# Statistics and additions between VectorE's taps, and VectorE's small results in PSUM, in the feed-forward of a transformer layer

### Which function is being tuned?

```python
def bit_linear(x, w):
    xq = x + jax.lax.stop_gradient(act_quant(x) - x)
    wq = w + jax.lax.stop_gradient(weight_quant(w) - w)
    return jnp.einsum('bsd,hd->bsh', xq, wq)
...
    h = bit_linear(x, w1)                       # 1024 -> 4096
    h = depthwise_conv1d(h.transpose(0, 2, 1), conv_w, conv_b)
    h = h.transpose(0, 2, 1)
    h = jax.nn.silu(h)
    return bit_linear(h, w2)                    # 4096 -> 1024
...
x = L0_attn_x                                   # 8 x 2048 x 1024
x = x + _L0_attn_ref(_layernorm(x, axis=-1), ...)
x = x + _L0_ffn_ref(_layernorm(x, axis=-1), ...)
```

### What was edited?

The next tokens' statistics move half a group forward and are cut into pieces: moments, largest and smallest value of one tile of 128 tokens each stand in a step of their own, between the first and the second tap; so do the output's additions. Batch 1's statistics move to the end of the attention. Rounding moves behind the running maximum. VectorE's own results (`amx`, most of the columns of the statistics' chain, the copy of the identity) lie in a PSUM bank, `psD`, which is made free by letting the transposes' bank `psTb` and `psNb` be one bank, with waits that keep their uses apart. A fourth buffer for loaded tokens is added, and the engines' steps for rounding and transposing the next tokens move with the statistics.

```diff
-        x1t = sb("x1t", [128, 3 * D], F32, esB)
-        amx = sb("amx", [128, GRP], F32, esB)
+        x1t = sb("x1t", [128, 4 * D], F32, esB)
         amf = sb("amf", [128, 2 * GRP], F32, esB)
         dg = sb("dg", [128, GRP], F32, esB)
         onesq = sb("onesq", [128, 128], F32, esB)
         x1g = sb("x1g", [128, 2 * D], F32, esB)
-        psTb = ps("psTb", [128, 1024], BF16, esB)
+
+        esT = ExitStack()
+        psTb = ps("psTb", [128, 1024], BF16, esT)
+        esT.close()
         psNb = ps("psNb", [128, 512], F32, esB)
+
+        psD = ps("psD", [128, 512], F32, esB)
...
+        def pcol(i, k, n):
+
+
+            if i < 2:
+                return lcol(i, k, n)
+            at = 384 + 48 * (i % 2) + 3 * k
+            return psD[:, at:at + n]
...
+        TAKEN = (1, 3)
...
-                if st >= 8:
-                    e.wait_ge(a_xqf, st - 2)
-                e.dma_start(out=x1t[:, (st % 3) * D:(st % 3 + 1) * D],
+                if st >= 9:
+                    e.wait_ge(a_xqf, st - 3)
+                e.dma_start(out=x1t[:, (st % 4) * D:(st % 4 + 1) * D],
                             in_=x1scr[128 * st:128 * (st + 1), :]
-                            ).then_inc(d_x1t[st % 3], 16)
+                            ).then_inc(d_x1t[st % 4], 16)
...
-                    if b == 4 and G < 7:
+                    if b == TAKEN[G > 0] + 1 and G < 7:
                         place_xqs(2 * G + 3)
-                    if b == 5 and G < 6:
+                    if b == TAKEN[G > 0] + 2 and G < 6:
                         place_xqs(2 * G + 4)
...
                 e.wait_ge(g_xqs, st + 1)
+                if st >= 5:
+
+                    e.wait_ge(a_srow, (st - 3) // 2)
...
+                e.wait_ge(a_xqT, min(2 * g + 5, NT))
...
+                    if s == 35:
+                        rstd2(1)
...
-                    if b == 2 and G < 7:
+                    if b == 1 and 1 <= G < 7:
                         rstd2(G + 1)
-                    if b == 3 and G < 7:
+                    if b == TAKEN[G > 0] and G < 7:
                         round_xq(G + 1, 0)
-                    if b == 4 and G < 6:
+                    if b == TAKEN[G > 0] + 1 and G < 6:
                         round_xq(G + 1, 1)
...
-            def stats(i, j):
-                st = batch(i)[j]
-                mv = lnc[:, 48 * (i % 2) + 2 * j:48 * (i % 2) + 2 * j + 2]
-                xs = tokens(e, st)
+            def moments2(i, j):
+                xs = tokens(e, batch(i)[j])
                 e.bn_stats(bn6b[:, 12 * j:12 * j + 6], xs[:, 0:512])
                 done(e.bn_stats(bn6b[:, 12 * j + 6:12 * j + 12], xs[:, 512:1024]))
-                e.tensor_reduce(lcol(i, 2, 3)[:, j:j + 1], xs, AX.X, ALU.max)
-                settled()
-                e.bn_aggr(mv, bn6b[:, 12 * j:12 * j + 12])
-                done(e.tensor_reduce(lcol(i, 3, 3)[:, j:j + 1], xs, AX.X,
+                settled()
+                mv = lnc[:, 48 * (i % 2) + 2 * j:48 * (i % 2) + 2 * j + 2]
+                done(e.bn_aggr(mv, bn6b[:, 12 * j:12 * j + 12]))
+
+            def largest(i, j):
+                xs = tokens(e, batch(i)[j])
+                done(e.tensor_reduce(pcol(i, 2, 3)[:, j:j + 1], xs, AX.X,
+                                     ALU.max))
+
+            def smallest(i, j):
+                xs = tokens(e, batch(i)[j])
+                done(e.tensor_reduce(pcol(i, 3, 3)[:, j:j + 1], xs, AX.X,
                                      ALU.max, negate=True))
 
             def mean_of(i, n):
                 return lnc[:, at:at + 2 * n].rearrange(
                     "p (n k) -> p n k", k=2)[:, :, 1]
 
-            def spread(i):
-
+            def variance(i):
                 n = len(batch(i))
                 settled()
                 e.tensor_scalar_add(lcol(i, 4, n), var_of(i, n),
                                     1e-5).then_inc(v_eps2, 1)
-                e.tensor_tensor(lcol(i, 12, n), lcol(i, 2, n), mean_of(i, n),
+
+            def factors(i):
+
+                n = len(batch(i))
+                settled()
+                e.tensor_tensor(pcol(i, 12, n), pcol(i, 2, n), mean_of(i, n),
                                 ALU.subtract)
-                done(e.tensor_tensor(lcol(i, 13, n), lcol(i, 3, n),
+                done(e.tensor_tensor(lcol(i, 13, n), pcol(i, 3, n),
                                      mean_of(i, n), ALU.add))
                 settled()
-                done(e.tensor_tensor(lcol(i, 7, n), lcol(i, 12, n),
+                done(e.tensor_tensor(pcol(i, 7, n), pcol(i, 12, n),
                                      lcol(i, 13, n), ALU.max))
-
-            def factors(i):
-                n = len(batch(i))
                 settled()
                 e.wait_ge(a_rstd2, i + 1)
-                done(e.tensor_tensor(lcol(i, 14, n), lcol(i, 7, n),
+                done(e.tensor_tensor(pcol(i, 14, n), pcol(i, 7, n),
                                      lcol(i, 6, n), ALU.mult))
                 settled()
-                done(e.tensor_scalar_max(lcol(i, 14, n), lcol(i, 14, n), 1e-5))
-                settled()
-                e.reciprocal(lcol(i, 12, n), lcol(i, 14, n))
-                done(e.tensor_scalar(lcol(i, 10, n), lcol(i, 14, n), 1.0 / 127.0,
-                                     smalls[:, 9:10], ALU.mult, ALU.mult))
-                settled()
-                done(e.scalar_tensor_tensor(lcol(i, 8, n), lcol(i, 12, n), 127.0,
+                done(e.tensor_scalar_max(pcol(i, 14, n), pcol(i, 14, n), 1e-5))
+                settled()
+                e.reciprocal(pcol(i, 12, n), pcol(i, 14, n))
+                done(e.tensor_scalar(pcol(i, 15, n), pcol(i, 14, n),
+                                     1.0 / 127.0, smalls[:, 9:10], ALU.mult,
+                                     ALU.mult))
+                settled()
+                e.tensor_copy(lcol(i, 10, n), pcol(i, 15, n))
+                done(e.scalar_tensor_tensor(lcol(i, 8, n), pcol(i, 12, n), 127.0,
                                             lcol(i, 6, n), ALU.mult, ALU.mult))
                 settled()
-                done(e.scalar_tensor_tensor(lcol(i, 13, n), mean_of(i, n), -1.0,
+                e.tensor_scalar_mul(lcol(i, 11, n), pcol(i, 15, n), -1536.0)
+                done(e.scalar_tensor_tensor(pcol(i, 13, n), mean_of(i, n), -1.0,
                                             lcol(i, 8, n), ALU.mult, ALU.mult))
                 settled()
-                e.tensor_scalar_add(lcol(i, 9, n), lcol(i, 13, n), 1536.0)
-                e.tensor_scalar_mul(lcol(i, 11, n), lcol(i, 10, n),
-                                    -1536.0).then_inc(v_lnc, 1)
+                e.tensor_scalar_add(lcol(i, 9, n), pcol(i, 13, n),
+                                    1536.0).then_inc(v_lnc, 1)
 
             e.memset(smalls[:, 7:8], 1536.0)
             moments(0)
                         norm_product(2 * hp + 2)
                     if s == 31:
                         place_bias(2 * hp + 2)
-                if hp == NP - 1 and s in (9, 12, 16):
-                    stats(0, s // 4 - 2)
-                if hp == NP - 1 and s == 16:
-                    spread(0)
-                if hp == NP - 1 and s == 21:
-                    factors(0)
+                if hp == NP - 1:
+                    if s in (12, 14, 17):
+                        moments2(0, (12, 14, 17).index(s))
+                        largest(0, (12, 14, 17).index(s))
+                        smallest(0, (12, 14, 17).index(s))
+                    if s == 17:
+                        variance(0)
+                    if s == 21:
+                        factors(0)
+                    if s in (29, 31):
+                        moments2(1, (s - 29) // 2)
+                        largest(1, (s - 29) // 2)
+                        smallest(1, (s - 29) // 2)
+                    if s == 31:
+                        variance(1)
+                    if s == 36:
+                        factors(1)
                 if slot in STEPS:
                     weight_step(6 + STEPS.index(slot))
                 if (hp, s) in ((2, 8), (4, 8)):
             attention_over(e)
             e.wait_ge(d_conv, 32)
 
-            def taps(q):
-                for j in range(4):
+            def taps(q, js):
+                for j in js:
                     hh = 4 * (q % 8) + j
                     sl = hs_quad(q)[:, GRP * j:GRP * (j + 1)]
                     e.wait_ge(a_tB, 4 * q + j + 1)
                                     ).then_inc(v_max, 1)
                 else:
                     e.wait_ge(v_max, q)
-                    done(e.tensor_reduce(amx[:], rows, AX.X, ALU.max,
+                    done(e.tensor_reduce(psD[:, 0:GRP], rows, AX.X, ALU.max,
                                          apply_absolute_value=True))
                     settled()
-                    e.tensor_tensor(top, top, amx[:], ALU.max
+                    e.tensor_tensor(top, psD[:, 0:GRP], top, ALU.max
                                     ).then_inc(v_max, 1)
 
```

(107 more changed lines are left out.)

### Where does the old version spend its time?

The page is one execution under the profiler, slowest core; times in us unless marked ns, Lnnn a source line. Parts: engine busy times, 40 slices in busy tenths (PEclk is TensorE's granted clock), DMA queues, the critical chain, the costliest instruction groups (busy, mean ns, idle before and its releaser), DMA issues.

```text
span 1046.5 us, 24048 instructions; the slowest of 8 cores (1037.0 to 1046.5 us)
## 1 busy us (share of the span) xinstructions
PE 903.7 (86%) x7442; PEld 546.6 (52%) x7508; DVE 760.5 (73%) x1189; ACT 709.2 (68%) x1116; POOL 629.9 (60%) x832
## 2 busy tenths in 40 slices
PE   1999898898878888977776588989999899999898
PEld 1454454454445454544564465656566566666433
DVE  2677566566686877772769799797988979888531
ACT  3553898888767787869797777667577666766200
POOL 2221756646455545422454968959598696979580
PEclk9999999999999999988888899999999999999899
DMA  8943757667576666674773222324333243332111
GB/s 267 326 143 117 251 172 243 210 211 213 178 221 210 222 213 206 214 250 161 218 235 115 98 79 67 143 97 159 105 113 127 80 127 102 121 122 82 41 52 69
DMA packets 38892, 166.94 MB, mean 160 GB/s; under 512 B 4977, under 2 KB 5106, under 8 KB 30066
## 3 DMA queue, kind: packets, MB, share of 16 engines
q1 hardware_dynamic: 34354, 148.62, 43.8%
q0 software_dynamic: 4416, 16.78, 4.6%
HBM read 140.22 MB, written 25.17 MB: 158 GB/s over the span
## 4 chain that ended last, share of the span: by engine, by line
PE 41%; DVE 17%; issue 12%; POOL 10%; ACT 9%; DMA 9%; SPq 1%; DVEq 1%; POOLq 0%; ACTq 0%
PE psO L912 11%; PE psM L894 11%; POOL hs L633 6%; DMA t1scr<-t8s 5%; PE psV L675 5%; PE psQK L700 4%; PE psS L758 3%; ACT PT L1055 3%; DVE hs L1439 3%; PE psPV L786 3%; DVE t1s L1274 2%; ACT hs L1106 2%; DMA t2scr<-t8s 2%; DVE amx L1458 2%; ACT tb L1110 2%
## 5 line engine op out<-in xcount | busy, mean ns | idle before, releaser
L1055 ACT ACTIVATE PT<-psS,nbias 128x1024 bf16<-128x1024 f32 (+1 forms) x320 | 300.9, 987 | 70.2 <-PE psS L758 34.5
L894 PE MATMUL psM<-xqT,w1b 128*128 128x258 bf16 x2048 | 250.7, 283 | 37.3 <-DVE hs L1439 37.1
L624 POOL TENSOR_TENSOR hs<-hs,tb 128x256 f32<-128x256 f32 x256 | 200.1, 811 | 97.8 <-DVE hs L1439 93.1
L894 PEld LDWEIGHTS psM<-xqT,w1b 128*128 128x128 fp8e4 x2048 | 204.4, 101 | 84.7 <-issue 46.8
L1106 ACT ACTIVATE hs<-psM,convb_s,convw_s 128x256 f32<-128x256 f32 x256 | 145.8, 569 | 92.1 <-PE psM L894 82.9
L633 POOL TENSOR_TENSOR hs<-hs,srow 128x256 f32<-128x256 f32 x256 | 190.1, 775 | 11.4 <-ACT srow L1124 11.4
L786 PEld LDWEIGHTS psPV<-vaug,PT 128*128 128x128 bf16 x2176 | 95.2, 100 | 62.7 <-issue 40.5
L786 PE MATMUL psPV<-vaug,PT 128*128 128x65 bf16 x2176 | 113.5, 198 | 14.4 <-DVE ctx L1255 13.0
L700 PE MATMUL psQK<-ln1T,wqkb 128*128 128x512 bf16 x429 | 116.2, 389 | 7.8 <-issue 3.8
L1110 ACT ACTIVATE tb<-psM,convw_s 128x256 f32<-128x256 f32 x256 | 121.1, 473 | 0.0
L1439 DVE SCALAR_TENSOR_TENSOR hs<-psM,convw_s,hs 128x256 f32<-128x256 f32 x256 | 108.2, 474 | 12.2 <-ACT tb L1110 11.7
(11 more groups left out here) (131 smaller groups left out, 1101.3 us busy)
## 6 DMA issues: line engine op xcount, KB each, us to landing
wbuf<-w1q SPq DMA_DIRECT2D x32, 1024.0 KB, 6.6
wbuf<-w2p SPq DMA_DIRECT2D x32, 1024.0 KB, 6.6
w1b<-t1scr SPq DMA_DIRECT2D x64, 512.0 KB, 3.4
x<-x SPq DMA_DIRECT2D x16, 512.0 KB, 16.3
wqkst<-wqk POOLq DMA_DIRECT2D x16, 512.0 KB, 7.0
x1scr<-x POOLq DMA_DIRECT2D x4, 2048.0 KB, 8.9
x1g<-x1scr SPq DMA_DIRECT2D x16, 512.0 KB, 4.3
out<-x1g SPq DMA_DIRECT2D x16, 512.0 KB, 2.6
```

The source lines that it names most:

```text
L624: e.tensor_tensor(hs_quad(q)[:, part], hs_quad(q)[:, part], tb_quad(q)[:, part], ALU.add).then_inc(g_add, 1)
L894: inst = e.matmul(psM[j][:, 0:GRP + 2], w1b[:, at:at + 128], xqT[:, x0:x0 + GRP + 2], start=(kc == 0), stop=(kc == 7))
L1055: e.activation(out=pt_unit(u).rearrange("p (h w) -> p h w", w=512)[:, :, 128 * j:512], in_=psS[u % 2][:].rearrange("p (h w) -> p h w", w=512)[
```

### How long did it take before?

| what | value |
|---|---|
| time, median of 3 executions | 1048.83 us (1047.77 to 1049.27) |
| the profiled execution's own time | 1048.06 us |
| its span, slowest core | 1046.5 us (cores 1037.0 to 1046.5) |
| busy over the span: TensorE, VectorE, ScalarE, GpSimd | 86%, 73%, 68%, 60% |
| tap of VectorE, L1439, from 600 us on | 196 seen, mean 473 ns |
| running maximum of VectorE: reduce L1458, combine L1461 | mean 1937 ns, 799 ns |
| slow instructions on two columns: L1348, L1357, L1360, L1351, L1363 | mean 677, 579, 579, 497, 496 ns |
| other instructions on two columns: L1336, L1338, L1341, L1353 | mean 153, 156, 161, 165 ns |
| statistics of 128 tokens: L1312, L1313, L1314, L1317 | mean 687, 676, 1202, 1166 ns |

### Faster or slower?

Change in run time: -3.1%.

The changed kernel takes 1015.2 us (median of four executions) where the kernel before took 1048.3 us beside it: a ratio of 0.9686, 95% interval 0.9666 to 0.9706, or 33 us less.

A forecast was written before the change was run, and what follows sets the result against it. VectorE was taken to set the pace at each group's start, leaving TensorE some 4 us per group behind its limit. The sum was 1049 - 12 (groups 2 to 5) - 6 (groups 0, 1, 6) + 1 (attention) = 1032 us, range 1018 to 1044.

The forecast's parts named there:

- VectorE's instructions were being held up beside GpSimd: Feed-forward groups: VectorE's own work gets shorter with its results in PSUM, together an estimated 3.9 us per group.
- combining the maximum: VectorE's running maximum, seven per group: 799 ns each against 473 ns with one operand in PSUM, 2.3 us per group.
- five small instructions, less a copy: VectorE's slow instructions on two columns fall from 0.5 to 0.68 us towards 0.16: about 1.8 us, less an added copy.
- Spreading the statistics removes the stall: At each feed-forward group's start, where VectorE sets the pace, spreading the statistics also removes the stall; no separate size given.
- the group should come close to TensorE's limit, 60.5 us: Groups 2 to 5 fall from 63.6 us to near 60.5, 3.1 us each, 12 us together.
- groups 0, 1 and 6: Feed-forward groups limited by VectorE in part: 2 us gained in each, 6 us together.
- The charge of 1 us for batch 1's statistics in the attention: Last attention pair: these statistics fall mostly into VectorE's idle time, so only 1 us is added.
- The way to the other side: Pieces between taps hold PSUM banks 1.2 us longer per step, TensorE waits, attention's end stretches: 1060 us; slower 0.09.

### Why the direction was right and the forecast gain too small

**The main cause of the measured outcome.** In groups 2 to 5 TensorE no longer waits for the other engines: its waits there fell from 18.0 us to 0.8, and a group from 63.67 us to the 57.85 that TensorE's own work takes. What made it wait was VectorE's work piled up in single steps. TensorE needs 6.97 us for a step, and four PSUM banks let it run at most one step ahead. Before, VectorE was busy 9.2, 8.7 and 8.5 us in the first three steps of a group; in the changed kernel it is busy at most 7.1 us in any step of groups 2 to 5. From the first tap of a step to that of the next (us, VectorE busy us and instructions, granted clock, DMA share, GB/s), steps 0 to 2 of group 3 before, steps 0 and 2 of the changed kernel, and step 1 with the statistics put back in one piece:

```profile
675.17:684.94 9.77, 9.17 (x15) 1.00 0.54 191
684.94:694.17 9.23, 8.71 (x21) 1.00 0.24 82
694.17:703.31 9.14, 8.51 (x16) 1.00 0.18 59
```

```profile
660.50:668.13 7.63, 7.11 (x12) 1.00 0.45 140
674.44:684.84 10.40, 6.71 (x20) 1.00 0.24 58
```

```profile
680.21:689.41 9.20, 8.68 (x19) 1.00 0.37 129
```

The 10.40 us are no contradiction: 3.7 of them are idle, most of it waiting for ScalarE, and TensorE does not wait there. The work counts, not the interval. With the statistics put back in one piece, and everything else as changed, the kernel took 1041.5 us instead of 1015.2. Pieces of 1.2 us bring the long steps down, and shorter instructions make room for the pieces: PSUM alone brought 10 us, the new order alone 13 us, both 33 us. TensorE's waits over the four groups tell why the halves are worth so little alone, since each moves part of them elsewhere:

| kernel | group, us | for VectorE's taps, us | for the next tokens from GpSimd, us | for the maximum and the scale, us |
|---|---|---|---|---|
| before | 63.7 | 11.2 | 1.2 | 5.6 |
| PSUM alone | 61.8 | 2.5 | 5.1 | 7.1 |
| the new order alone | 61.5 | 4.1 | 5.4 | 4.2 |
| changed, the maximum's combination back in SBUF | 60.0 | 0 | 5.3 | 4.2 |
| changed, the rounding back ahead of the maximum | 60.5 | 0 | 0 | 6.4 |
| changed, the statistics back in one piece | 62.4 | 6.5 | 4.2 | 3.8 |
| changed | 57.9 | 0 | 0 | 0 |

Why the waits for GpSimd's tokens are there with either half and gone with both, no run takes apart.

**VectorE's instructions were being held up beside GpSimd: right.** The forecast was 2.3 us per group for combining the maximum and 1.8 us for five small instructions, less a copy. Combining fell from a mean of 749 to 425 ns over all groups, 18.1 us in 56 of them, or 2.3 us per group of seven. The chain of small ones gave less: from the inverse root on, eight instructions of together 3.25 us became nine of 1.96 us, 1.3 us per group. One of them still reads two tensors from SBUF and takes 607 ns. With the combination alone back in SBUF the kernel took 1026.3 us, a ratio of 0.9805 against 0.9686, so that some 12 of the 33 us hang on this one instruction; GpSimd's own instructions get shorter with it (618.4 us busy against 632.0), which the forecast had left out.

**Spreading the statistics removes the stall: right, and under-weighed.** It was given one clause, and the sum rested on VectorE's shorter instructions. The runs turn this round: the shorter instructions without the order leave a group at 61.8 us, and VectorE spends part of what it gained waiting for GpSimd's scaling ahead of the rounding (63 us of it, 52 in the kernel before). The change's move of the rounding behind the maximum was not in the forecast at all; with the rounding put back alone the kernel took 1023.3 us, some 3 us of the difference being lower clock after TensorE's waits.

**The step that failed: "the group should come close to TensorE's limit, 60.5 us".** The limit was read from TensorE's busy time in a stretch of 80 us of the kernel before, 74.68 us or 59.4 per group, with 1.1 us on top for which no row was given. The true limit is 57.8 us, and the group came to 57.85: TensorE had been 5.8 us per group behind its limit, where the forecast had some 4. The 59.4 were too large for two reasons. The stretch of 80 us is not a whole number of groups; over one whole group, from VectorE's first maximum of a group to that of the next, TensorE was busy 58.51 us before and 57.65 in the changed kernel (us; busy us and instructions of PE, PEld, DVE, ACT, POOL; granted clock, DMA share, GB/s):

```profile
686.50:750.05 63.55, 58.51 (x406) 38.37 (x405) 56.16 (x88) 43.67 (x81) 51.21 (x67) 1.00 0.35 117
```

```profile
728.95:786.78 57.83, 57.65 (x406) 38.69 (x405) 52.12 (x89) 43.25 (x82) 50.25 (x67) 1.00 0.36 119
```

And busy time grows with waits: a run of 32 matmuls that takes 3.52 us in the chain shows as 3.68 us of busy time, and one of 16 as 3.62 instead of 3.45. The last matmuls' modelled ends count as busy, and only where the next run follows at once are they covered. That group had six waits before and one in the changed kernel; I estimate five times 0.16, or 0.8 us, which is the 0.86 between the two rows. The chain's own durations, 55.8 us for the products plus 2.1 us for transposes, maximum and scale, would have given 57.9. Four groups with 5.8 us instead of 3.1 us each are 23.3 instead of 12 us, and this is the larger part of the miss.

**The other terms.** For groups 0, 1 and 6 the forecast was 6 us; on the profiled cores they gave 4.9, 3.8 and -1.6, together 7.1 us, and by the medians over all cores 5.3, 6.1 and -1.6, together 9.8. Group 6 had taken 55.62 us before, less than the 55.8 us of its products, which points to a first maximum that came late and a lag made up within the group; without the lag there was nothing to make up. The charge of 1 us for batch 1's statistics in the attention did not show: the first maximum of group 0 came at 506.8 us before and at 506.9 in the changed kernel, by the medians over the cores. Group 0 took 45.6 us with the new order alone and 50.1 us with PSUM alone, which points to statistics that now lie elsewhere. The end, from group 7's first maximum on, changed by 0.6 us by the medians, and nothing was expected.

**The way to the other side did not come.** Pieces between the first and second tap were to hold the PSUM banks and make TensorE wait. In the changed kernel TensorE's waits for the taps over the four steady groups went from 11.2 us to none that the profile shows. A piece delays the later taps by about 1.2 us, but a step's work, 7.1 us at most, hardly exceeds TensorE's 6.97 us and falls below it in the steps beside it.

### What carries over to other kernels?

Where two engines hand work over step by step with little buffering, compare their times step by step, not as sums: 8.5 to 9.2 us against 6.97 in three steps cost time although VectorE's 56.2 us per group were below TensorE's 57.8. Read an engine's limit from the chain of waits in a stretch where it is that engine alone, not from its busy share, and take whole rounds of the loop. Shortening instructions and moving them may be worth little one by one and much together, so a half that measures small is not yet useless.

### What did the runs show of the hardware?

An instruction of VectorE with two tensors in SBUF took 426 ns when it began while GpSimd stood and 921 ns on the mean when it began during one of GpSimd's scalings, and it then ended 0.28 to 0.29 us after that scaling, 35 times of 35; with one of the tensors in PSUM it took 424 to 426 ns every time. On two columns, where there is almost nothing to read, the same kind of instruction took 677 ns on the mean from 600 us on and 150 to 170 ns with an operand in PSUM: the wait does not shrink with VectorE's own size. Two instructions on two columns that read only one tensor were slow as well, 497 and 496 ns; reading it from PSUM they took 168 and 161 ns.

It goes the other way round too. In the changed kernel's timeline a rounding that begins just ahead of a scaling takes 0.68 us, and the scaling 1.22 us, where four scalings in a row take 2.78 us, 0.70 each; a rounding that begins 0.14 us after an addition of GpSimd's takes 1.13 us. VectorE's timeline and GpSimd's (start us, us, instruction):

```profile
639.08 0.68 DVE L1536 TENSOR_SCALAR hqb<-hs 128x1024 f16<-128x1024 f32 x1
...
652.83 1.13 DVE L1536 TENSOR_SCALAR hqb<-hs 128x1024 f16<-128x1024 f32 x1 [0.21 <-POOL hs L650]
```

```profile
639.12 1.22 POOL L650 TENSOR_TENSOR hs<-hs,srow 128x256 f32<-128x256 f32 x1
...
649.94 2.78 POOL L650 TENSOR_TENSOR hs<-hs,srow 128x256 f32<-128x256 f32 x4
...
652.69 3.23 POOL L641 TENSOR_TENSOR hs<-hs,tb 128x256 f32<-128x256 f32 x4
```

The same section of the Trainium skill ("SBUF — State Buffer", "Who interferes with whom") says that the one that issues first has the shared ports for its whole instruction and the other is blocked, and that conversions and operations with a scalar can be among those that take them; these five rows agree, as single instances. The rounding reads and writes SBUF in the changed kernel as before; whether it would gain from PSUM was not tried.
